# Another order of the head, group 1's neighbour term added in PSUM by TensorE, and group 2's x turned on the chip

### Which function is being tuned?

```python
s = adj_f @ node_feats[:, 0]                 # zero where a row has no neighbour
neigh_term = s[:, None] * jnp.sum(w_neigh, axis=1)[None, :]
x = _layernorm(x + relu(x @ w_self.T + neigh_term))

deg = jnp.sum(mask, axis=1, keepdims=True)   # mask = adj > 0
agg = mask @ x / jnp.maximum(deg, 1.0)
combined = jnp.concatenate([x @ W_self + b_self, agg @ W_nb + b_nb], axis=-1)
x = _layernorm(x + relu(combined @ W_comb + b_comb))
```

### What does the change do?

- Layer 0's products run in the order of groups 0, 2, 3, 4, 5, 6, 7, 1, with other PSUM banks and in other places between the row sums.
- Group 2's x is loaded early and turned by TensorE; its turned copy is no longer loaded.
- Group 1's layer-0 products stay in the bank `acc0`. The product of `srow` with `wnparts` (the row sum of `w_neigh`, zero outside the three rows of x's parts) is accumulated onto them; VectorE then does the relu and the residual straight from PSUM. The reference sets s to zero in a row without neighbours; there all parts of the sum are zero.
- Two rows of group 1's aggregate run before its last chunks are summed, and the products of group 0's and group 1's columns with row 0 of the aggregate move.
- ScalarE's x1 and y casts stand behind other chunks (`SPLIT_BEHIND`).

```diff
@@ -32,12 +32,14 @@
 GD = TPG * D
-TURNED = 2
+TURNED = 3
 PAIRED = (1, 2)
-SPLIT_BEHIND = {0: (8, 11, 8, 13), 1: (6, 9, 9, 12), 2: (6, 9, 10, 13), 3: (11, 14, 11, 15), 4: (13, 15, 13, 15),
+L0_ORDER = [0, 2, 3, 4, 5, 6, 7, 1]
+SPLIT_BEHIND = {0: (7, 11, 7, 13), 1: (4, 7, 7, 11), 2: (7, 10, 10, 13), 3: (11, 14, 11, 15), 4: (13, 15, 13, 15),
                 5: (15, 15, 15, 15), 6: (15, 15, 15, 15)}
...
-        L0_BANK = {g: work if g == 6 else [acc0[1], work[0]] if g == 7 else [L4, L5] for g in range(GROUPS)}
+        L0_BANK = {1: acc0, 3: work, 5: work, 7: work}
+        L0_BANK.update({g: [L4, L5] for g in range(0, GROUPS, 2)})
         L1_BANK = [L4, T, L5, L4]
-        TP_BANK = {g: [T, L5 if g else acc0[0]] for g in range(GROUPS)}
+        TP_BANK = [T, L5]
         END_BANKS = {GROUPS - 1: work, 0: acc0, 6: [L4, L5], 5: [T, Sb], 4: work, 3: acc0, 2: [L4, L5]}
         LAST_BANKS = [T, Sb, work[0], work[1]]
...
@@ -199,8 +205,9 @@
             pool.dma_start(xc[:, :], xcol).then_inc(S["xc_in"], 16)
             pool.dma_start(x_in[1], xtile[1]).then_inc(x_got[1], 16)
             pool.dma_start(wn_r, wnT).then_inc(S["wn_in"], 16)
-            for g in (2, 3):
-                pool.dma_start(x_turned[g], xT[g]).then_inc(xT_got[g], 16)
+            pool.dma_start(comb[:, :], comb_d).then_inc(S["comb_in"], 16)
+            pool.dma_start(x_in[2], xtile[2]).then_inc(x_got[2], 16)
+            pool.dma_start(x_turned[3], xT[3]).then_inc(xT_got[3], 16)
             for dst, src in ((ws_r, wsT), (wb_r, wbT), (wc_r, wc), (bc_r, bcol)):
                 pool.dma_start(dst, src).then_inc(S["raw_in"], 16)
             pool.dma_start(biasb[:, :], bcomb[0:1, :].broadcast_to((P, D))).then_inc(S["bcomb_in"], 16)
...
             nc.vector.memset(xsv[:, 3, :], 1.0).then_inc(S["xs_ready"], 1)
             def take_xT(n):
+                g, half = n // 2, n % 2
                 dve.wait_ge(S["turned"], n + 1)
-                if n >= 2:
-                    dve.wait_ge(S["l0_ready"], n - 1)
-                half = n % 2
-                nc.vector.tensor_copy(x0T[:, :].rearrange("p (h i) -> p h i", h=DH)[:, :, half * D:(half + 1) * D],
+                if g == 1:
+                    dve.wait_ge(S["l0_ready"], half + 1)
+                nc.vector.tensor_copy(x_turned[g].rearrange("p (h i) -> p h i", h=DH)[:, :, half * D:(half + 1) * D],
                                       work[half][:, :].rearrange("p (h i) -> p h i", h=DH)
                                       ).then_inc(S["xT_taken"], 1)
...
                 nc.vector.tensor_copy(l0_32[:, g * GD + half * 2 * D:g * GD + (half + 1) * 2 * D],
                                       L0_BANK[g][half][:, :]).then_inc(S["l0_taken"], 1)
...
                                           ).then_inc(S["srow_ready"], 1)
-            def degrees(g):
+            def columns_sum(g):
                 dve.wait_ge(S["comb_ready"], g + 1)
                 turned = T[:, :].rearrange("p (k q r) -> p k r q", q=4, r=SREP)[:, :, 0:TPG, :]
                 nc.vector.tensor_reduce(sparts[:, :].rearrange("p (k r) -> p k r", r=TPG), turned, AX.X, ALU.add
                                         ).then_inc(S["comb_taken"], 1)
+            def degrees(g):
+                n = g + 1 if g == 0 else g
                 dve.wait_ge(S["comb_taken"], g + 1)
                 parts = sparts[:, :].rearrange("p (k r) -> p k r", r=TPG)
                 nc.vector.tensor_reduce(ssum[:, :], parts[:, :, 0:3], AX.X, ALU.add).then_inc(S["ssum_ready"], 1)
-                dve.wait_ge(S["ssum_ready"], g + 1)
+                dve.wait_ge(S["ssum_ready"], n)
...
             def residual(g, tiles):
                 x = x_in[g]
-                dve.wait_ge(S["scol_ready"], g + 1)
-                dve.wait_ge(S["l0_taken"], 2 * g + 2)
+                if g == 1:
+                    dve.wait_ge(S["summed"], tiles[-1] + 1)
+                    dve.wait_ge(x_got[g], 16)
+                    for k in tiles:
+                        nc.vector.scalar_tensor_tensor(out=x[:, k * D:(k + 1) * D], in0=of_tile(acc0, k), scalar=0.0,
+                                                       in1=x[:, k * D:(k + 1) * D], op0=ALU.max, op1=ALU.add
+                                                       ).then_inc(S["u_ready"], 1)
+                    return
+                dve.wait_ge(S["scol_ready"], g + 1 if g == 0 else g)
+                dve.wait_ge(S["l0_taken"], 2 * L0_ORDER.index(g) + 2)
                 for k in tiles:
                     pre = l0_32[:, g * GD + k * D:g * GD + (k + 1) * D]
                     nc.vector.scalar_tensor_tensor(out=pre, in0=wnsum[:, :], scalar=scol[:, k:k + 1], in1=pre,
                                                    op0=ALU.mult, op1=ALU.add).then_inc(S["pre_ready"], 1)
                 dve.wait_ge(x_got[g], 16)
                 for k in tiles:
-                    dve.wait_ge(S["pre_ready"], g * TPG + k + 1)
+                    dve.wait_ge(S["pre_ready"], (g if g == 0 else g - 1) * TPG + k + 1)
                     nc.vector.scalar_tensor_tensor(out=x[:, k * D:(k + 1) * D],
...
                 if g == 2:
-                    dve.wait_ge(S["l0_ready"], 2 * TURNED)
+                    dve.wait_ge(S["l0_ready"], 2 * GROUPS)
...
+            dve.wait_ge(S["comb_in"], 16)
+            dve.wait_ge(S["wprod_taken"], 1)
+            nc.vector.tensor_scalar(wnparts[:, :], wnsum[:, :], comb[:, 0:1], None, ALU.mult
+                                    ).then_inc(S["wnparts_ready"], 1)
             take_xT(2)
             take_xT(3)
-            for e in range(1, 4):
+            take_xT(4)
+            take_xT(5)
+            for e in range(2, 4):
                 take_l0(e, 0)
                 take_l0(e, 1)
             dve.wait_ge(S["raw_in"], 64)
...
             dve.wait_ge(S["wsum_ready"], 1)
             nc.vector.tensor_scalar(wmax[:, :], acc0[0][:, 0:2], 2.0 ** -100, None, ALU.max
...
                                                in1=side(w_hi, c), op0=ALU.mult, op1=ALU.subtract
                                                ).then_inc(S["wparts_ready"], 1)
-            take_l0(4, 1)
+            take_l0(6, 0)
+            take_l0(6, 1)
             dve.wait_ge(S["wprod_ready"], 4)
...
@@ -513,13 +543,18 @@
             FIRST, LAST, ALL = range(0, 2), range(2, TPG), range(TPG)
             for g in range(GROUPS):
+                if g == 2:
+                    close_row(1)
                 copy_sums(g)
-                if g == 2:
-                    close_row(1)
-                degrees(g)
+                if g == 1:
+                    residual(g, FIRST)
+                    columns_sum(g)
+                else:
+                    columns_sum(g)
+                    degrees(g)
                 if g in PAIRED:
-                    residual(g, FIRST)
+                    if g != 1:
+                        residual(g, FIRST)
                     normed(g, FIRST)
                     residual(g, LAST)
                     split_x1(g, 0)
@@ -531,18 +566,12 @@
                 else:
                     residual(g, ALL)
                     normed(g, ALL)
-                    if g == 0:
-                        take_l0(5, 0)
-                        take_l0(5, 1)
                     split_x1(g, 0)
                     split_x1(g, 1)
                     if g == 0:
-                        take_l0(6, 0)
-                        take_l0(6, 1)
-                    take_l1(g, ALL)
-                    if g == 0:
                         take_l0(7, 0)
                         take_l0(7, 1)
...
@@ -633,30 +662,38 @@
                 last.then_inc(S["turned"], 1)
             def layer0_products(n):
-                g, half = n // 2, n % 2
+                g, half = L0_ORDER[n // 2], n % 2
                 if n == 0:
                     pe.wait_ge(S["w0_in"], 16)
                 if g < TURNED:
-                    pe.wait_ge(S["xT_taken"], n + 1)
+                    pe.wait_ge(S["xT_taken"], 2 * g + half + 1)
                 elif half == 0:
                     pe.wait_ge(xT_got[g], 16)
-                if g == 6:
+                if g == 3:
                     pe.wait_ge(S["xT_taken"], 2 * TURNED)
-                elif n == 14:
-                    pe.wait_ge(S["bias_steps"], 1)
-                elif n == 15:
-                    pe.wait_ge(S["l0_taken"], 13)
-                elif n >= 2:
+                elif g == 1:
+                    pe.wait_ge(*((S["wscale_steps"], 1), (S["bias_steps"], 1))[half])
+                elif g == 2:
                     pe.wait_ge(S["l0_taken"], n - 1)
+                elif g > 3:
+                    pe.wait_ge(S["l0_taken"], n - 3)
                 for k in range(2):
                     for h in range(DH):
                         o = h * IW + (2 * half + k) * P
-                        last = mm(L0_BANK[g][half][:, k * D:(k + 1) * D], x_turned.get(g, x0T)[:, o:o + P],
-                                  w0[:, h * D:(h + 1) * D], start=(h == 0), stop=(h == DH - 1))
```

(106 more changed lines are left out.)

### What did one profiled run look like?

The page is one execution under the profiler, slowest core; times in us unless marked ns, Lnnn a source line. Parts: engine busy times, 40 slices in busy tenths (PEclk is TensorE's granted clock), DMA queues, the critical chain, the costliest instruction groups (busy, mean ns, idle before and its releaser), DMA issues.

```text
span 357.1 us, 6890 instructions
## 1 busy us (share of the span) xinstructions
PE 338.4 (95%) x2775; PEld 267.9 (75%) x2775; DVE 205.8 (58%) x783; ACT 166.1 (46%) x205; POOL 13.8 (4%) x26
## 2 busy tenths in 40 slices
PE   8778999789999999999999999999999999999992
PEld 5566675546857967867896789678877888888882
DVE  3325796984967557436705740575026999461965
ACT  1344879788689686566574573200011233220200
POOL 8000000000000000000000300000000000000000
PEclk9999999999999999999999999999999999999998
DMA  7999999999999969996993983000000112200110
GB/s 241 412 402 409 409 406 409 410 407 396 408 404 384 411 237 345 348 336 228 339 324 136 334 322 112 1 2 2 2 0 3 59 61 93 86 33 27 51 41 30
DMA packets 23856, 80.89 MB, mean 226 GB/s; under 512 B 2720, under 2 KB 3376, under 8 KB 23824
## 3 DMA queue, kind: packets, MB, share of 16 engines
q1 hardware_dynamic: 21456, 72.16, 53.1%
q0 software_dynamic: 2368, 8.28, 6.1%
HBM read 76.24 MB, written 4.19 MB: 225 GB/s over the span
## 4 chain that ended last, share of the span: by engine, by line
PE 72%; DMA 15%; DVE 6%; ACT 4%; issue 1%; SPq 1%
PE work L719 37%; DMA arena<-adjT_dram 15%; PE acc L719 10%; PE L L768 7%; PE L L719 6%; ACT mask L233 3%; PE S L703 3%; PE T L719 2%; PE S L719 2%; PE T L768 2%; PE L L751 1%; PE T L712 1%; PE T L751 1%; DVE x1T_lo L425 1%; DVE stats L403 1%
## 5 line engine op out<-in xcount | busy, mean ns | idle before, releaser
L719 PE MATMUL work<-yhl,mask 128*128 128x256 f16 x1312 | 147.0, 273 | 0.0
L719 PEld LDWEIGHTS work<-yhl,mask 128*128 128x128 fp8e4 x1312 | 128.4, 98 | 16.3
L233 ACT ACTIVATE mask<-arena 128x1024 fp8e4<-128x1024 int32 x95 | 98.4, 1054 | 48.3 <-DMA arena<-adjT_dram 48.1
L719 PE MATMUL acc<-yhl,mask 128*128 128x256 f16 x384 | 44.8, 273 | 0.0
L719 PEld LDWEIGHTS acc<-yhl,mask 128*128 128x128 fp8e4 x384 | 37.1, 98 | 6.9 <-issue 2.5
L233 ACT ACTIVATE mask<-mask 128x1024 fp8e4<-128x1024 int32 x33 | 34.3, 1055 | 8.6 <-DMA mask<-adjT_dram 8.6
L425 DVE TENSOR_TENSOR x1T_lo<-T,x1T_hi 128x512 f16<-128x512 f32 x8 | 5.5, 690 | 56.5 <-ACT x1T_hi L238 56.5
L283 ACT ACTIVATE mask<-mask,shift,rstd 128x256 f32<-128x256 f32 x20 | 10.4, 589 | 32.6 <-DVE shift L603 32.6
L432 DVE SCALAR_TENSOR_TENSOR yhl<-L,yhl 128x256 f16<-128x256 f32 x24 | 10.2, 423 | 22.5 <-ACT yhl L244 22.4
L238 ACT CAST x1T_hi<-T 128x512 f16<-128x512 f32 x8 | 4.6, 578 | 39.5 <-PE T L751 39.5
L703 PE MATMUL S<-mask,xs 128*32 128x512 fp8e4 x256 | 18.5, 382 | 4.0 <-ACT mask L233 4.0
(11 more groups left out here) (143 smaller groups left out, 362.6 us busy)
## 6 DMA issues: line engine op xcount, KB each, us to landing
arena<-adjT_dram SPq DMA_DIRECT2D x95, 512.0 KB, 6.8
mask<-adjT_dram SPq DMA_DIRECT2D x33, 512.0 KB, 8.8
mask<-xtile_dram POOLq DMA_DIRECT2D x7, 512.0 KB, 7.2
mask<-xT_dram POOLq DMA_DIRECT2D x6, 512.0 KB, 19.9
out_dram<-mask SPq DMA_DIRECT2D x10, 256.0 KB, 2.1
mask<-xtile_dram SPq DMA_DIRECT2D x1, 512.0 KB, 3.4
mask<-wc_dram POOLq DMA_DIRECT2D x1, 512.0 KB, 15.1
out_dram<-spare SPq DMA_DIRECT2D x2, 256.0 KB, 2.8
```

Source lines behind the costliest of these rows:

```text
L233: nc.scalar.activation(mask8[:, o:o + CT * IW], stage[slot_of(n)], ACT.Sign, saturate=False).then_inc(S["mask_ready"], 1)
L719: last = mm(dst, mask8[:, o:o + P], yhl[:, (2 * j + part) * D:(2 * j + part + 1) * D], start=(clear and part == 0), stop=(stop and part == ...
```

### How long did it take before?

| | before |
|---|---|
| median of 3 runs | 359.41 us (358.18 to 360.91) |
| the profiled execution | 358.94 us, its span 357.1 us |
| TensorE busy | 338.4 us, 95% |
| VectorE busy | 205.8 us, 58% |
| ScalarE busy | 166.1 us, 46% |
| DMA, 0 to 100 us | about 1.0 of the 16 engines, 400 GB/s |
| moved | 80.89 MB |

### What happened to the run time?

The kernel now needs 0.69% more time.

| | before | changed |
|---|---|---|
| median of 20 runs | 359.65 us (358.08 to 362.17) | 362.0 us (360.49 to 363.17) |
| ratio | 1 | 1.0069, 95% interval 1.0051 to 1.0086 |
| the profiled execution | 358.94 us, span 357.1 us | 360.87 us, span 358.8 us |
| TensorE busy | 338.4 us | 341.7 us |

What follows compares the result with a forecast made beforehand. Adjacency chunks and VectorE's chain bound the kernel up to about 64 us, TensorE's queue from near 104 us; 2.0 + 0.5 - 1.75 - 1.3 - 0.5 = about -1.1 us gave 358.3 us, range 355.8 to 361.0.

Steps and rivals of the forecast that it cites:

- New wait in group 2: Group 2, with row 0's products pulled ahead of its sums: may open a new wait of about 0.5 us.
- Added work on TensorE: Turning group 2's x, eight transposes, 1.1 us, and four fp32 neighbour-term products, 0.9 us: together 2.0 us of cost.
- Early idle time fills, and most of that is given back: Head: waits of 1.61, 1.80 and 1.4 us get filled, but gain is kept only where something useful follows.
- Two rows done early: Two rows of group 1's aggregate run before its last chunk, near 63 us: a gain of 1.75 us.
- the shorter chain in group 1: VectorE's chain in group 1 loses additions and small steps, shortening TensorE's waits: a gain of 1.3 us.
- 0.5 us from the transfer not made near 70 us: Group 2's x is not loaded near 70 us; 1.3 us less transfer frees chunks: a gain of 0.5 us.
- No idle time behind 104 us: TensorE becomes the limit near 104 us and has no idle time afterwards.
- strongest way to slower: x and turned x arrive late, early idle stays, 2.0 us extra work and some 2 us group 2 wait remain: 362 us.

### Why was the prediction wrong?

The prediction was 1.1 us faster, 358.3 us, in a range of 355.8 to 361.0; the kernel took 362.0 us, 2.4 more than before and above that range. The main cause of the loss is the order in group 2. TensorE did all 3.5 us of row 0's products of group 1 ahead of the last sums of group 2, and those sums start VectorE's chain for group 2's x1. The copy of the sums came at 89.69 us instead of 87.62, and TensorE then waited 1.43 and 0.56 us for x1 where it had not waited before. With TensorE's order there put back in the changed kernel it took 360.02 us, 1.0021 (0.9997 to 1.0045) of the kernel before; with that order alone (and VectorE's part of it) put into the kernel before, it took 362.42 us, 1.0092 (1.0062 to 1.0123).

Rows that the points below read, first of the kernel before:

```profile
21.91 7.17 PE L657 MATMUL L<-w,mask 128*128 128x256 f32 x32
29.01 0.61 PE L703 MATMUL S<-mask,xs 128*32 128x512 fp8e4 x6
```

and of the changed one (the last two chunks of group 1 on ScalarE, their sums on TensorE, and the fp16 products of group 1's diagonal with those behind them):

```profile
60.53 2.08 ACT L240 ACTIVATE mask<-arena 128x1024 fp8e4<-128x1024 int32 x2
63.39 0.40 PE L740 MATMUL S<-mask,xs 128*32 128x512 fp8e4 x4
81.53 3.66 PE L756 MATMUL work<-yhl,mask 128*128 128x256 f16 x32
85.03 3.66 PE L756 MATMUL acc<-yhl,mask 128*128 128x256 f16 x32
```

- **New wait in group 2, forecast at 0.5 us: the step that failed.** The prediction saw that row 0's products were pulled ahead of group 2's sums, but gave the wait 0.5 us without working it out. It measured 1.99 us (1.43 and 0.56), and the stretch from group 1's diagonal to the third tile's layer-1 products grew from 20.73 to 22.95 us, 2.2 us. Relative to TensorE's diagonal the copy of the sums moved back by the full 3.5 us of those products (8.16 us behind it instead of 4.67). Closing group 1's row ahead of the copy did shorten the chain behind it (from copy to third tile 16.06 us before, 14.79 after), which is 1.3 us against 3.5.
- **Added work on TensorE, forecast at 2.0 us: mis-sized, 3.3 us by busy time.** The neighbour term was priced at 0.9 us from eight records in 1.89 us. In fp32 each product leaves two records in the trace, so these eight were four products, and the price should have been 1.9 us; the term's four products took 1.10 and 1.03 us. The transposes leave one record each, and their price of 1.1 us was right. In the kernel before sixteen fp32 products of 256 columns, 32 records, took 7.10 us from start to start, 0.44 us each; in the changed one 32 fp16 ones took 3.50 us, 0.11 us each. The Trainium skill (FP8 and Floating Point Precision, section TensorE Precision Notes) counts four passes through the array for true FP32; the trace agrees in proportion, 0.44 beside 0.11 us. But the work was not what set the time: with TensorE's order in group 2 put back, its busy time stayed at 341.8 us and the loss was gone but for 0.21%. With the term taken back to VectorE TensorE was busy for 2.6 us less, and the kernel took 363.08 us (ratio 1.0115, 1.0062 to 1.0168), no gain.
- **Early idle time fills, and most of that is given back: right in outcome.** The waits of 1.61 and 1.80 us went, and the sums of group 1 were still copied at 63.84 us (64.13 before). The prediction put that down to the last chunk of group 1 alone. In the changed kernel a second thing holds it up: TensorE waited 1.23 us near 58 us for a bank of PSUM, which VectorE freed late, since ScalarE's y cast ahead of it stood behind a chunk; and from 58.76 us on TensorE shows no idle time up to the copy. ScalarE had the last two chunks of group 1 ready by 62.61 us, and TensorE came to their sums at 63.39 us, 0.8 us later. So up to about 0.8 us was to be had there, an estimate from these two times that no run tried. The 1.1 us of transposes were counted as a cost in full, and no cost of theirs shows: with group 2's turned x loaded again and the transposes gone the kernel took 361.61 us, beside 362.0 and 361.4 us with them.
- **Two rows done early and the shorter chain in group 1, forecast at 1.75 and 1.3 us: too much.** Together with the term they gave 1.13 us, from the copy of the sums to the diagonal: 17.69 us instead of 18.82. The chain's first half, from the copy to the first x1, became 1.0 us shorter (5.23 us instead of 6.27) and not 1.5. TensorE's own work between the copy and the turn became about as much shorter (5.29 us to 4.15), so its wait for x1 stayed at 1.43 us.
- **0.5 us from the transfer not made near 70 us: not seen.** DMA moved 387 GB/s in group 2's stretch instead of 403, and TensorE had waited for no chunk there before.
- **No idle time behind 104 us: nearly.** A wait of 0.76 us for group 4's x1 appeared at 157.7 us; a second execution of the same kernel had 0.24 us. ScalarE's cast stood behind a late chunk. Moving it in ScalarE's queue did not cure that: with the cast one chunk earlier the waits were 0.41 and 0.92 us and the time 361.1 us, beside 361.4 us unaltered. The Trainium skill (Perfetto Trace Analysis, section Tensor Engine Instruction (MATMUL, LD_WEIGHTS)) calls ScalarE's execution queue strictly first in, first out; the trace agrees in the order: TensorE had turned the first part of x1 by 154.79 us, and the cast began at 156.39 us, behind a conversion that waited for its chunk until 155.42 us. Why the chunks come later in this stage in the kernels with the late order of group 2 stays open. In the profiled executions of the changed kernel and of the three others with that order and the cast in the same place the wait was 0.24 to 0.88 us, and it was absent in the kernel before and in the one with the order put back.

The stretches of the two first profiles add up to the 1.7 us between their spans. Up to the copy of group 1's sums the changed kernel is 0.3 us ahead, where the 1.1 us of transposes were forecast as a loss. In group 1 it gains 1.1 us, where 2.2 were forecast (1.75 and 1.3 less 0.9 for the term). In group 2 it loses 2.2 us, forecast 0.5. Behind the third tile it loses 0.9 us, forecast none, most of it the wait near 158 us. The medians differ by 2.4 us. The arrival of chunks in the head differs by about 1 us from one execution to the next, so single profiles are compared by stretches between events and not by their ends.

The prediction's strongest way to slower named 362 us, and that is what was measured, but in part by luck: the 2 us of new wait in group 2 came, while the early idle time that it needs did not stay, and the work that it counts at 2.0 us was about 3.

### What carries over to other kernels?

Where TensorE feeds a long chain on another engine that feeds it again, the work that starts the chain goes first, and filler goes behind it. Idle time filled ahead of a point that something else sets is worth only what can then be done before that point. Count the products, not the records: compare the number of records of a line with the calls in its source before pricing a new product from it.

### What did the runs show of the hardware?

An fp32 product of 128x256 leaves two records and takes 0.44 us, against 0.11 us in fp16, while an fp32 transpose of 128x128 leaves one record, eight in 1.1 us. TensorE's busy time did not rank these kernels: with 341.8 us of it and the order of before in group 2 the kernel took 1.0021 of the time of the one with 338.4 us, and with 339.1 us and the late order it took 1.0115.
